# Two-layer graph network: where the last scaling of a node unit and the scaling of message rows are done

### What does this kernel compute?

```python
# layer 0: mean over the edges of each (target, type), one weight matrix per type
seg = dst * n_rel + edge_type
agg = segment_sum(x[src], seg) / max(cnt, 1)
h = relu(einsum('nri,rio->no', agg, W_rel) + x @ W_root + b)
x = layernorm(x + h)
# layer 1: a message for each edge, a sum over edges, an update for each node
m = relu(concat(x[src], x[dst], edge_attr) @ msg_W1 + b1) @ msg_W2 + b2
aggregated = segment_sum(m, dst)
u = relu(concat(x, aggregated) @ upd_W1 + ub1) @ upd_W2 + ub2
return layernorm(x + layer_norm(x + u) * gamma + beta)
```

### What was edited?

The last scaling of a unit (`f_norm3`, 8 tiles on ScalarE) leaves tiles 5 to 7 to Pool, which does them between its gathers, with a semaphore of its own (`f_o_pool`) that the store and two functions of VectorE wait on as well. The scaling of the message rows of a block (`a_scale`, two tiles) moves from VectorE to ScalarE, behind the second copy of `dT` and ahead of the squares; the copy of the source indices stays on VectorE (`a_sources`).

```diff
--- before.py
+++ after.py
@@ -329,6 +329,7 @@
             sem(f"f_{n}") for n in ("x1T_ps", "x1T", "u_ps", "uT", "c_ps", "v_ps", "w", "ss"))
         f_sds, f_rss, f_r, f_stats, f_mvs, f_nm, f_o = (sem(f"f_{n}") for n in ("sds", "rss", "r", "stats", "mvs", "nm", "o"))
         f_out = sems("f_out")
+        f_o_pool = sem("f_o_pool")
 
         a_y, a_x, a_prev = sems("a_y"), sems("a_x"), sems("a_prev")
         a_staged, a_ysc, a_src, a_xT_ps, a_yT_ps, a_xT, a_agg, a_r_ps, a_s, a_stats, a_mvs, a_x1 = (
@@ -507,6 +508,8 @@
                 if not u.within(0, NU):
                     return
                 sp.wait_ge(f_o, u.n + 1)
+                apart(sp)
+                sp.wait_ge(f_o_pool, u.n + 1)
                 if isinstance(u.v, int) and u.n == NU - 1:
                     sp.wait_ge(f_out[u.back(1).slot], u.back(1).times(16))
                 apart(sp)
@@ -656,6 +659,16 @@
             for s in range(2):
                 pool.wait_ge(p_stored[s], 16 * (NI // 2))
             pool.wait_ge(s_idx, 1)
+            def norm3(u):
+                if not 0 <= u < NU:
+                    return
+                pool.wait_ge(f_nm, u + 1)
+                if u >= 2:
+                    pool.wait_ge(f_out[u % 2], 16 * (u // 2))
+                for t in range(5, 8):
+                    ins = pool.tensor_scalar(do[u % 2][:, t, :], dr[u % 2][:, t, :], rs[:, 8 + t:9 + t], nm3[:, t:t + 1], ALU.mult, ALU.add)
+                ins.then_inc(f_o_pool, 1)
+
             for b in range(NB + 3):
                 slot = b % 2
                 if b < NB:
@@ -669,6 +682,7 @@
                     after(pool, a_s, b - 1)
                     for j in range(2):
                         gather(xd[slot][:, j, :], A["x"], x_idx[:, 2 * b + j:2 * b + j + 1], a_x[slot])
+                norm3(b - 3)
                 if b == 2:
                     pool.wait_ge(s_ready, 1)
                     for s in range(2):
@@ -1156,7 +1170,7 @@
                 act.wait_ge(f_nm, u.n + 1)
                 if u.back(2).within(0, NU):
                     act.wait_ge(f_out[u.slot], u.back(2).times(16))
-                for t in range(8):
+                for t in range(5):
                     ins = act.activation(do[u.slot][:, t, :], dr[u.slot][:, t, :], ACT.Identity,
                                          bias=nm3[:, t:t + 1], scale=rs[:, 8 + t:9 + t])
                 ins.then_inc(f_o, 1)
@@ -1167,6 +1181,16 @@
                 act.wait_ge(a_xT_ps, b.n + 1)
                 after(act, a_r_ps, b.n)
                 copy(xdT[:, :], aX_ps[:, 0:BL]).then_inc(a_xT, 1)
+
+            def a_scale(b):
+                if not b.within(0, NB):
+                    return
+                act.wait_ge(a_staged, b.n + 1)
+                act.wait_ge(a_y[b.slot], b.times(32))
+                after(act, a_yT_ps, b.n)
+                for j in range(2):
+                    ins = act.activation(ysc[:, j, :], ya_s[b.slot][:, j, 0:D], ACT.Copy, scale=ast[b.slot][:, j:j + 1])
+                ins.then_inc(a_ysc, 1)
 
             def phase2(b):
                 f_relu(b, 0)
@@ -1175,6 +1199,7 @@
                 f_relu(b, 1)
                 a_copy(b.back(-1))
                 f_copy(b.back(-1), 1)
+                a_scale(b.back(-1))
                 f_squares(b, 0)
                 f_squares(b, 1)
                 f_deviations(b.back(-1))
@@ -1183,6 +1208,7 @@
             f_copy(At(0, 0), 0)
             f_copy(At(0, 0), 1)
             a_copy(At(0, 0))
+            a_scale(At(0, 0))
             f_deviations(At(0, 0))
             each(act, NB + 2, 4, 4, phase2, 4)
 
@@ -1627,6 +1653,7 @@
                 dve.wait_ge(f_sds, b.n + 1)
                 if b.back(3).within(0, NU):
                     dve.wait_ge(f_o, b.n - 2)
+                    dve.wait_ge(f_o_pool, b.n - 2)
                 dve.reciprocal(rs[:, :], sd[:, :]).then_inc(f_rss, 1)
 
             def f_shift(u, b):
@@ -1641,6 +1668,7 @@
                 dve.wait_ge(f_rss, b.n + 1)
                 dve.wait_ge(f_w, u.n * 2 + 2)
                 after(dve, f_o, u.n - 1)
+                after(dve, f_o_pool, u.n - 1)
                 for t in range(8):
                     ins = stt(out=dr[u.slot][:, t, :], in0=dw[:, t, :], scalar=rs[:, t:t + 1], in1=dx1[u.quarter][:, t, :],
                               op0=ALU.mult, op1=ALU.add)
@@ -1673,15 +1701,11 @@
                 apart(dve)
                 cp(ast[b.slot][:, :], inv_last[:, 0, bass.ds(b.n * 2, 2)]).then_inc(a_staged, 1)
 
-            def a_scale(b):
+            def a_sources(b):
                 if not b.within(0, NB):
                     return
-                dve.wait_ge(a_staged, b.n + 1)
                 dve.wait_ge(a_y[b.slot], b.times(32))
-                after(dve, a_yT_ps, b.n)
-                for j in range(2):
-                    ins = ts(ysc[:, j, :], ya_s[b.slot][:, j, 0:D], ast[b.slot][:, j:j + 1], None, ALU.mult)
-                ins.then_inc(a_ysc, 1)
+                apart(dve)
                 cp(src_idx[:, bass.ds(b.n * 2, 2)], ya_s[b.slot][:, :, 2 * D]).then_inc(a_src, 1)
 
             def a_sums(b):
@@ -1739,7 +1763,7 @@
                 f_aggr(b.back(1))
                 f_gamma(b, 1)
                 a_stage(b.back(-2))
-                a_scale(b.back(-1))
+                a_sources(b.back(-1))
                 a_sum(b)
                 a_bn(b)
                 a_sums(b.back(-1))
@@ -1751,7 +1775,7 @@
 
             a_stage(At(0, 0))
             a_stage(At(0, 1))
-            a_scale(At(0, 0))
+            a_sources(At(0, 0))
             f_inverses(At(0, 0))
             a_sums(At(0, 0))
             each(dve, NB + 2, 4, 4, phase2, 4)
```

### What does the profiler show before the change?

How to read it: one execution, slowest core, us unless ns; L and a number is a source line. 1 busy time by engine, 2 the same in 40 slices (tenths; PEclk the granted TensorE clock), 3 DMA queues, 4 the chain that set the end, 5 groups by cost and what they waited for, 6 DMA issues and landing times. The chain is left out here.

```text
span 2699.1 us, 66067 instructions
## 1 busy us (share of the span) xinstructions
PE 2221.3 (82%) x14671; PEld 1694.5 (63%) x14671; DVE 2241.9 (83%) x9639; ACT 1843.5 (68%) x5943; POOL 1647.5 (61%) x1642
## 2 busy tenths in 40 slices
PE   0677767778778888758999999999999699999997
PEld 0555545556565655537777777777777477777775
DVE  7478887988887898967999999899999867778776
ACT  0377765666565777627888888888888755555554
POOL 3777604665555556544666666666666467777775
PEclk9889988999998999979999999999999899999998
DMA  1277765655555565664666666666666555555553
GB/s 29 80 262 271 272 245 172 212 191 199 200 196 190 191 208 193 195 127 138 200 201 211 210 210 206 204 212 210 211 208 206 168 141 148 145 147 146 145 141 80
DMA packets 336730, 493.98 MB, mean 183 GB/s; under 512 B 52893, under 2 KB 248470, under 8 KB 336654
## 3 DMA queue, kind: packets, MB, share of 16 engines
q1 hardware_dynamic: 282062, 391.88, 44.8%
q0 software_dynamic: 54592, 101.31, 14.2%
HBM read 262.65 MB, written 235.32 MB: 184 GB/s over the span
## 5 line engine op out<-in xcount | busy, mean ns | idle before, releaser
L624 POOL DMA_INDIRECT ya<-in_edge_attr,trec x216 | 209.4, 969 | 269.9 <-DMA ya_d<-ya 219.0
L1064 ACT ACTIVATE dx<-ds,zero,d_rs 128x128 f32<-128x128 f32 x784 | 330.9, 483 | 29.0 <-DMA x_nodes<-dx 28.2
L1102 ACT ACTIVATE junk<-bank,neg_off 128x256 bf16<-128x256 f32 (+1 forms) x416 | 217.5, 523 | 156.4 <-PE bank L713 155.6
L710 PE MATMUL bank<-ident,dx 128*128 128x128 f32 x1568 | 246.0, 293 | 93.1 <-DMA dx<-in_x 42.9
L624 POOL DMA_INDIRECT xs<-in_x,trec x216 | 234.8, 1087 | 139.5 <-DMA trec<-trec_d 73.9
L1160 ACT ACTIVATE dx<-ds,nm,rs 128x128 f32<-128x128 f32 x784 | 312.0, 483 | 6.8 <-DVE nm L1636 2.0
L624 POOL DMA_INDIRECT xd<-in_x,x_idx x196 | 186.8, 953 | 194.6 <-DVE as L1702 155.6
L627 POOL DMA_INDIRECT trec_d<-rec,t_i x196 | 213.5, 1089 | 101.2 <-issue 63.1
L627 POOL DMA_INDIRECT x_d<-ax,last_idx x196 | 215.0, 1097 | 95.0 <-issue 78.0
L710 PEld LDWEIGHTS bank<-ident,dx 128*128 128x128 f32 x1568 | 184.0, 148 | 130.9 <-issue 61.6
L624 POOL DMA_INDIRECT ya_s<-ya_d,ya_idx x196 | 193.4, 987 | 89.5 <-issue 59.1
(11 more groups left out here) (342 smaller groups left out, 6660.4 us busy)
## 6 DMA issues: line engine op xcount, KB each, us to landing
dx<-in_x SPq DMA_DIRECT2D x98, 512.0 KB
x_d<-dx SPq DMA_DIRECT2D x98, 512.0 KB
x_nodes<-dx SPq DMA_DIRECT2D x98, 512.0 KB
dx<-x_nodes SPq DMA_DIRECT2D x98, 512.0 KB, 4.4
out<-dx SPq DMA_DIRECT2D x98, 512.0 KB, 3.1
ya_d<-ya SPq DMA_DIRECT2D x54, 520.0 KB, 4.9
wt<-in_L_gnn_W_rel SPq DMA_DIRECT2D x216, 64.0 KB
prev_r<-prev_d SPq DMA_DIRECT2D x98, 128.0 KB
```

The lines of the kernel that those rows point to most:

```text
L624: pool.indirect_dma_start(dst, None, table, bass.IndirectOffsetOnAxis(at, 0)).then_inc(s, 16)
L710: return pe.transpose(ps, rows_, ident[0:n, 0:n])
L1064: ins = act.activation(dx1[u.slot][:, t, :], ds[u.slot][:, t, :], ACT.Identity, bias=zero[:, 0:1], scale=d_rs[:, t:t + 1])
L1102: act.activation(junk[:, t % 2, 0:width], rank_ps[t % 2][:, 0:width], ACT.Relu, bias=neg_off[:, 0:1], accum_out=rank[b.slot][:, t:t + 1]). ...
```

### What were the times without the change?

| | |
|---|---|
| time, median of 3 runs | 2698.03 us (2695.62 to 2703.96) |
| profiled execution: time, span | 2700.85 us, 2699.1 us |
| busy over the span: PE, DVE, ACT, POOL | 82%, 83%, 68%, 61% |
| stretch 1500 to 1600 us (dense stage of the change): PE, DVE, ACT, POOL busy | 92.22%, 92.57%, 88.25%, 65.32% |
| granted TensorE clock in that stretch | 1.00 |

### What happened to the run time?

The edit cost 0.75% of the run time.

The kernel after takes 2722.97 us (median of 10 runs) where the kernel before, beside it, took 2697.53 us: ratio 1.0075, 95% interval 1.0056 to 1.0094, slower by 25 us. The stage of the change carries it: from the first to the last of VectorE's reciprocals of this stage it lasts 925.9 us before and 947.5 us after, 21.6 us more.

A forecast was written before the change was run, and what follows sets the result against it. TensorE, VectorE and ScalarE were taken to share the limit, with ScalarE's lengthened chain deciding: 8.55 + 1.0 = 9.55 us a unit against 9.33, about +0.2 us x 98 units, +18 us, giving 2716 us, range 2672 to 2740.

The forecast's parts named there:

- the chain: Dense stage, TensorE's root products over ScalarE's copies and squares to TensorE's next centring: 2.24 to about 3.04 us, wait about 1.0.
- three operations of Pool at 0.3 us each: Pool's last scalings of tiles 5 to 7: near 0.3 us each, priced by another full-tile operation, fitting into Pool's waits.
- the 2.2 us that it names: TensorE's own work between root products and next centring, about 2.2 us, too little to hide a 3.04 us chain.
- relu and gathered rows: TensorE's other waits, about 0.6 of 0.78 us idle a unit, should go because relu and message rows come earlier.
- the 8.55 us of before: TensorE's part of a unit, to which the centring's wait of 1.0 us was added, giving 9.55 us.
- The 1.19 us: ScalarE's three dropped last scalings, 3 x 0.398 us, freed before the xdT copy: mostly a longer wait for TensorE's banks.
- the other side: Earlier relu lets TensorE reach root products early enough to hide the chain: unit about 8.95 us, near 2660; faster 0.28.
- the 18 us: Dense stage's predicted loss: about +0.2 us a unit x 98 units, from the centring's longer wait; slower 0.57.

### Why the direction and size were right, and the main cause was not

The main cause of the measured loss (2697.53 to 2722.97 us, +0.75%) is that Pool's three scalings fill Pool's queue, the instructions that Pool runs one after another: with Pool's part of the change alone the kernel took 2715.87 us, +0.63% (0.41 to 0.84), and Pool waited for VectorE only 2.3 us in 700 us (109.0 before); with ScalarE's part alone the kernel took 2697.65 us, no loss. That the queue is a limit is shown with the chain out of the way: with the scaling of the message rows called earlier the kernel took 2706.98 us, and leaving one indirect write out of Pool's queue then brought it to 2692.09 us, while the same write left out of the kernel before saved nothing (2717.91 us beside 2707.43). ScalarE's longer chain, from TensorE's root product over ScalarE's copies, scalings and squares to TensorE's next centring, is a second limit beside it.

A turn below is the time of one unit in this stage: the mean of the turns under 11 us, 9.31 us before and 9.53 us after.

- **The step that failed: three operations of Pool at 0.3 us each, which fit into Pool's waits.** They take 0.606 us each, 1.82 us a turn. Before the change Pool had 1.45 us of waits for VectorE in 9.33 us (700 us for 75 units), so its own work and gaps were 7.88 us; 7.88 + 1.82 = 9.70 us is more than that. That sum could have been made from the profile before, but for the operation's price, which was taken from another operation of Pool (0.297 us). In the trace after, Pool waits for other engines only 0.14 us a turn, and a unit takes 9.59 us (700 us for 73).
- **The chain was read correctly, its worth was not.** The prediction said that the scaling, put between ScalarE's copies and squares, would raise the wait of TensorE's centring from 0.19 to about 1.0 us; it rose to 0.84 us. It put the chain at 3.04 us, and it is 2.72 us in the turn shown: the scalings moved the squares back by 0.59 us, not by 0.80, and the centring followed the squares 0.10 us sooner. Its 1.0 us goes with TensorE's own work in the chain as the trace has it, 2.04 us (1603.83 to 1605.87), not with the 2.2 us that it names. But by the prediction this alone should cost 0.2 us a turn, put at 18 us (its terms, 9.55 - 9.33 us for 98 units, give 21.6). With the chain alone, and no work on Pool, the kernel took 2697.65 us: in a turn TensorE waited 0.71 us for the squares (about 1.0 predicted), 0.17 us for relu and gathered rows (0.53 before; the prediction let them go altogether), and was busy 8.41 us, where the prediction kept the 8.55 us of before. The wait for the rows fell most, from 27.7 to 2.9 us in 700 us. Whether that is VectorE's 0.56 us less a turn, or only TensorE coming to the rows later, stays open.
- **Two limits side by side.** With the scaling called earlier, the chain is gone and a turn falls from 9.53 to 9.43 us, Pool's. With an indirect write of Pool left out, Pool waits 1.51 us a turn again and the turn is 9.44 us, the chain's (9.32 us with no scaling by Pool; VectorE's slower residual may make the difference). With both edits it is 9.22 us. Each edit alone gives back about 0.1 us, the two together 0.31 us. In time the earlier scaling alone took 16 us off; for the write alone it is less clear, since that kernel, at 2729.17 us, lies 11 us above the kernel before without the same write, which was itself slower than with it, for a reason that was not found.
- **What ScalarE gave away was worth nothing where it stood.** With the scaling ahead of the squares, a turn is 9.34 us with eight last scalings on ScalarE and 9.32 us with five (three tiles scaled by nobody). The 1.19 us became a longer wait for TensorE's banks, 13.1/75 = 0.17 us with eight and 99.3/75 = 1.32 us with five, as predicted.
- **What is left when neither limit binds.** With the scaling called earlier and the three tiles scaled by nobody, the kernel took 2673.50 us, 0.79% (0.52 to 1.06) less than before. That is near the 2660 us of the other side that the prediction named, a hidden chain, but here the chain was shortened and some work left out, so a kernel that does all the work need not gain as much. Either limit alone takes the gain away: 2695.90 us with the chain and no work of Pool, 2706.98 us with Pool's work and no chain. The scaling called earlier with all eight tiles on ScalarE, which leaves no work out, was not run.
- **VectorE beside Pool.** VectorE's residual, with two inputs in SBUF, rose from 340 to 367 ns and, with the scaling called earlier, to 379 ns; with three tiles scaled by nobody it took 341 ns. The Trainium skill's page "GPSIMD Engine Reference", section Specifications, says that Pool's SBUF interfaces are shared with VectorE and contend with its instructions that have two SBUF inputs; the trace agrees: the statistics, with one input, stayed at 277 ns. How much of the turn that costs was not isolated. Between 2692.09 us (Pool scales, neither limit) and 2673.50 us (three tiles scaled by nobody) lie 18.6 us, 0.17 us a turn; the residual's 8 x 29 ns are 0.23 us and would cover it, but no run shows that they do. So of the 33.5 us that Pool's scalings cost once the chain is gone (2706.98 against 2673.50), 14.9 us are shown to be the queue; the rest is open, and leaving the write out may itself cost some of it.

So the predicted 2716 us was near 2722.97 us in part by luck: the 18 us were put down to the chain, which alone cost nothing, and Pool's part, which the prediction had called free, alone cost 18 us. The named chain is real: taken out of the change, it gives back 16 us.

### What carries over to other kernels?

An engine that issues transfers has a program too: add up its instructions, the gaps between its issues and its real waits for one turn of the loop before giving it work, and price the work by the same operation on that engine; here the price of another operation was half of it. Where two limits lie near each other (9.43 and 9.32 us a turn), undoing one gives back little (9.53 to 9.43 or 9.44 us); undo both in one run (9.22 us) before calling either harmless. A step given to an engine with waits costs by its place in the order: the same 0.69 us behind a wait lengthened the chain that TensorE hung on, and ahead of it vanished in the wait. And where turns alternate between short and long ones, a median can mislead: between the two kernels without either limit (2692.09 and 2673.50 us) the medians (9.20 and 8.73 us) differ by 0.47 us, the means by 0.17, and the times by 18.6 us, 0.19 us for each of 98 units.

### What did the runs show of the hardware?

- A scaling of a 128 x 128 fp32 tile with two scalars for each partition takes 0.606 us on Pool (0.44 to 0.98 us), an effective 0.398 us on ScalarE, and the scaling with one scalar 0.280 us on VectorE. The Trainium skill's page "GPSIMD Engine Reference", section Engine selection, calls Pool roughly at line rate for one input; an instruction on so small a tile does not show that here, Pool takes about twice VectorE's time. No run separates the rate from a fixed cost of each instruction.
- An indirect transfer of 128 rows holds Pool 0.95 to 1.05 us on average and the next instruction starts about 0.30 us later, so six of them a turn are some 7.7 us of Pool's time.
